# Unused bf16 products on TensorE inside the attention loop of a graph network

**Trace summary.** How to read it: one execution, slowest core, us unless ns; L and a number is a source line. 1 busy time by engine, 2 the same in 40 slices (tenths; PEclk the granted TensorE clock), 3 DMA queues, 4 the chain that set the end, 5 groups by cost and what they waited for, 6 DMA issues and landing times.

```text
span 1022.8 us, 19879 instructions
## 1 busy us (share of the span) xinstructions
PE 827.6 (81%) x4796; PEld 715.2 (70%) x4796; DVE 728.0 (71%) x2575; ACT 386.7 (38%) x1069; POOL 613.3 (60%) x597
## 2 busy tenths in 40 slices
PE   5439988987988789878897898796559899988984
PEld 2238877887877678767786787786448687776873
DVE  8738767576767666776576767765798887887853
ACT  3623233223322332233223322330676554655540
POOL 0276667666666676676666766750046667666662
PEclk9856676676667666766676667667779999999997
DMA  5894454444444444453445444530132222222221
GB/s 161 187 197 107 127 148 121 117 117 146 117 121 121 136 120 117 125 146 110 115 121 146 115 115 120 153 94 12 66 100 58 66 55 66 62 61 63 56 68 31
DMA packets 103350, 109.51 MB, mean 107 GB/s; under 512 B 36803, under 2 KB 81807, under 8 KB 103311
## 3 DMA queue, kind: packets, MB, share of 16 engines
q0 software_dynamic: 25600, 66.10, 24.0%
q1 hardware_dynamic: 77719, 43.07, 15.9%
HBM read 97.94 MB, written 11.16 MB: 107 GB/s over the span
## 4 chain that ended last, share of the span: by engine, by line
PE 36%; DMA 17%; issue 14%; POOL 12%; SPq 11%; DVE 8%; ACT 1%; DVEq 1%; POOLq 0%
PE ps_q L1728 18%; POOL kv L802 12%; DMA qwin<-q_tab 11%; PE ps_c L1712 6%; DMA kv<-hs_tab,idx 4%; SPq L561 3%; PE ps_f L1791 2%; PE ps_f L1792 2%; PE ps_c L1708 2%; SPq L575 2%; SPq L568 1%; PE ps_r L1747 1%; DVE sc L1046 1%; SPq L597 1%; SPq L577 1%
## 5 line engine op out<-in xcount | busy, mean ns | idle before, releaser
L763 POOL DMA_INDIRECT kv<-kv_tab,idx x416 | 442.7, 1064 | 243.1 <-issue 121.3
L802 POOL DMA_INDIRECT kv<-hs_tab,idx x176 | 170.2, 967 | 150.7 <-DMA hs_tab<-qkv 65.0
L1728 PE MATMUL ps_q<-qwin,ST 128*128 128x128 f32 x832 | 205.8, 429 | 60.2 <-DMA qwin<-q_tab 60.2
L1536 ACT ACTIVATE S<-iota,nloc 128x128 f32<-128x128 f32 x384 | 122.1, 389 | 319.3 <-PE ps_r L1747 319.0
L1728 PEld LDWEIGHTS ps_q<-qwin,ST 128*128 128x128 f32 x832 | 180.6, 321 | 63.6 <-issue 62.3
L1040 DVE TENSOR_TENSOR prod<-kv,ps_q 128x512 f32<-128x512 f32 (+1 forms) x128 | 74.4, 582 | 157.8 <-PE ps_q L1728 157.3
L1747 PE MATMUL ps_r<-wv,S 128*128 128x137 f32 x832 | 141.1, 336 | 0.0
L1747 PEld LDWEIGHTS ps_r<-wv,S 128*128 128x128 f32 x832 | 139.0, 248 | 0.4
L1880 PE MATMUL ps_r<-qkv,xt 128*128 128x128 f32 x800 | 92.0, 275 | 0.8 <-ACT xt L1638 0.8
L1880 PEld LDWEIGHTS ps_r<-qkv,xt 128*128 128x128 f32 x800 | 90.6, 192 | 1.1 <-issue 1.1
L1712 PEld LDWEIGHTS ps_c<-we,attr_s 128*128 128x128 f32 (+1 forms) x256 | 63.0, 321 | 28.5 <-DMA attr_s<-in_attr 20.7
(11 more groups left out here) (263 smaller groups left out, 1190.0 us busy)
## 6 DMA issues: line engine op xcount, KB each, us to landing
dloc_b<-dloc_tab SPq DMA_DIRECT2D x32, 416.0 KB, 4.5
kv<-kv_tab,idx POOLq DMA_INDIRECT x416, 2.8
attr_s<-in_attr SPq DMA_DIRECT2D x32, 192.0 KB
kv<-hs_tab,idx POOLq DMA_INDIRECT x176
kv_tab<-qkv SPq DMA_DIRECT2D x4, 640.0 KB, 3.4
x_tab<-x SPq DMA_DIRECT2D x32, 64.5 KB, 2.8
qwin<-q_tab SPq DMA_DIRECT2D x32, 64.0 KB, 3.8
xwin<-in_x SPq DMA_DIRECT2D x32, 64.0 KB
```

What stands on the lines that cost most here:

```text
L763: pool.indirect_dma_start(out=kv[:, b, t, :], out_offset=None, in_=kv_tab, in_offset=bass.IndirectOffsetOnAxis(ap=idx[:, b, t:t + 1], axis ...
L802: pool.indirect_dma_start(out=kv[:, j, t, 0:D], out_offset=None, in_=hs_tab, in_offset=bass.IndirectOffsetOnAxis(ap=idx[:, j, t:t + 1], ax ...
L1536: A.activation(S[:, b, t, :], iota[:], ACT.Abs, bias=nloc[:, g, t:t + 1] if known(g) else nloc[:, bass.ds(g, 1), t:t + 1].rearrange("p g t ...
L1728: mm = M.matmul(ps_q[c % 2][:, (t - t0) * D:(t - t0 + 1) * D], ST[:, b, t, :], qwin[:, b, :], start=True, stop=True)
```

**Timings so far.**

| what | value |
|---|---|
| median of 3 runs | 1027.81 us (1027.16 to 1029.94) |
| the profiled execution | 1025.31 us, its span 1022.8 us |
| TensorE matmul busy | 827.6 us (81%) |
| TensorE weight load busy | 715.2 us (70%) |
| VectorE busy | 728.0 us (71%) |
| ScalarE busy | 386.7 us (38%) |
| GpSimd busy | 613.3 us (60%) |
| mean granted TensorE clock | 0.756 |
| granted clock, 300 to 400 us | 0.67 |
| granted clock, 730 to 900 us | 0.94 |

**Reference program.**

```python
h = jnp.maximum(_layernorm(x), 0.0)
# layer 0: attention over the edges of each target node
Q, K, V = h @ Wq + bq, h @ Wk + bk, h @ Wv + bv            # (nodes, 8, 16)
scores = sum(Q[dst] * K[src], -1) * scale + (edge_attr @ We + be)
exp_s = exp(scores - segment_max(scores, dst)[dst])
probs = exp_s / segment_sum(exp_s, dst)[dst]
x = x + segment_sum(probs[:, :, None] * V[src], dst) @ Wo + bo
# layer 1: h1 = logmap0(relu(layernorm(x))) @ W.T + b
h = jnp.maximum(_layernorm(x), 0.0)
x = x + expmap0(segment_sum(h1[src] * (dinv[src] * dinv[dst])[:, None], dst))
```

**Change tried.** In five places of `step`, TensorE runs 4, 5, 4, 4 and 4 products of a 128x128 bf16 matrix with 512 columns of bf16. They read constant tiles and write `ps_s[1]`, and nothing reads the results. TensorE also waits once, before the first group, until the first one-hot tiles of the sources are there.

```diff
+BUSY = (4, 5, 4, 4, 4)
...
+        busy_cols = rep_hi[:].rearrange("p m t -> p (m t)")[:, 0:512]
...
+            def stay_busy(n):
+
+                for _ in range(n):
+                    M.matmul(ps_s[1][:], iota_b[:], busy_cols, start=True, stop=True)
+
...
             def step(g, b, edges=True, nodes=True, more=True):
                 if edges:
+                    stay_busy(BUSY[0])
                     query(g, b, (2, 3))
                 if nodes:
                     window_sums(g - 1, 1 - b, edges)
                 elif edges:
                     turned_front(g)
                 if edges:
+                    stay_busy(BUSY[1])
                     wait_apart(pe, s_cf, g + 1, (s_part, 1))
                     M.transpose(p_c1, c1[:, b, 0:P], ident[0:H, 0:H]).then_inc(s_cfT, 1)
...
                     mm.then_inc(s_hist, 1)
+                    stay_busy(BUSY[2])
                     pe.wait_ge(s_v2, g + 1)
                     M.transpose(p_v2, bx[:, :, 0], ident[:]).then_inc(s_v2T, 1)
+                    stay_busy(BUSY[3])
                     wait_apart(pe, s_cb, g + 1, (s_part, 1))
                     M.transpose(p_c2, c2[:, 1:P + 1], ident[0:H, 0:H]).then_inc(s_cbT, 1)
                 if edges and more:
                     query(g + 1, 1 - b, (0,))
                 if nodes:
+                    if edges and more:
+                        stay_busy(BUSY[4])
                     pe.wait_ge(s_agn, g)
                     M.transpose(ps_f[:, 0:D], agn[:], ident[:]).then_inc(s_agTp, 1)
...
                 query(0, 0, (0, 1))
+                pe.wait_ge(s_oh, 2)
                 step(0, 0, nodes=False)
```

**Estimate beforehand.** TensorE's work order and clock were taken to pace the attention loop; net 3.4 us a group, counted as 2.3 over 31 groups, saves 70 us, giving 955 us, range 900 to 1,025.

**Effect.** The kernel now needs 6.8% less time.

The kernel with the unused products takes 959.09 us (median of 8 runs, 954.0 to 962.12) against 1028.97 us before on the same chip. The ratio is 0.932, with a 95% interval from 0.930 to 0.934: 7% faster. The profiled execution has a span of 957.1 us against 1022.8, and its mean granted clock is 0.955 against 0.756.

The account below looks back on a forecast made before the run.

Parts of the forecast that it names:

- the later stage: After the attention loop: the clock already stands near 0.95 there, so nothing was to change.
- the sum: Per attention group: about 5 us saved by the clock less about 1.6 us for eight products, net 3.4 us.
- the thirteen products: In the group's half with waits: cost 2.6 us, about what TensorE waits there (0.7 for `c2`, 2 for `qwin`).
- TensorE's half of the group: From 358.1 to 368.3, TensorE alone at clock 0.50: about 10.2 us, to shrink by about 5 at 1.00.
- the eight products: On the chain, before the late queries and before `agn` is turned: cost about 1.6 us at the high clock.
- The discount: Gain per group counted as 2.3 us instead of 3.4, part turning into waits for VectorE, GpSimd and gathers.
- The way to the other side: Query and bias records hold the clock at 0.50; eight products cost 3.4 us a group, about 1,130 us; slower 0.18.

**Why the prediction was right.**

The forecast was 955 us, 70 us saved out of 1028; measured were 959.09, 69.9 us less than the kernel before on the same chip. The mechanism was right, and so was the forecast that the later stage would not change: the attention loop alone became 66.1 us shorter and the whole span 65.7. That the total came out within 4 us owes something to luck: the sum gave more and was cut by an estimate for reasons that the trace does not bear out.

- **The clock is the cause, as forecast.** The kernel before spent about two thirds of the attention loop at the lower of TensorE's levels (mean 0.67 of 2.4 GHz); with the products the loop stands at 1.00, and eight records of the query product take 1.15 us instead of 2.07. The main cause of the gain is that the waits of TensorE for VectorE's `c2` and for the transfer of `qwin` are filled, so that the clock does not fall. With only the thirteen products in that half of the group the kernel took 951.46 us; with only the other eight it took 1066.77; with all 21 but 64 columns wide, which leaves the waits open, it took 1036.61 at a clock of about 0.66 to 0.71 in the loop; in the same series the kernel before took 1027.11.
- **Short waits let the clock fall, and the length of a single one does not decide it by itself.** In the kernel before, waits for `qwin` of 1.0 to 3.4 us, each shortly behind one of 0.7 us for `c2`, were followed by a fall. With the products the wait for `qwin` fell from 55.8 to 11.4 us in all and the clock went from 0.67 to 1.00, though single waits of up to 1.66 us for `qwin` were left. The Trainium skill, "TensorE: Matmul & The Clock Gate", section "Loop structure matters more than you think", says that the loop nest decides whether the clock stays up, and names a long wait for a transfer between the products as what lets it down. The runs agree that such waits inside the loop let it fall.
- **TensorE's half of the group was sized nearly right.** The query and bias work was to shrink from 10.2 us by 5, and the eight products among it were to add 1.6, which makes about 6.8. In one group read in detail it became 7.2, of which 1.83 are the products, so that the work itself went to 5.4; over 29 groups the half went from 10.36 to 7.43 us, 2.9 us less where the sum had 3.4.
- **The thirteen products in the other half were taken as wholly hidden, and that was not quite so.** They last 1.25, 1.04 and 1.03 us as records, about 2.8 us at their pace of 0.215, and stand where waits of 0.7 us for `c2` and of about 2 for `qwin` were. The part of the group that holds them grew by 0.6 us, from 6.25 to 6.84. With twice the products the kernel took 1085.79 us: each further product cost 0.195 us of its 0.215, so the room is used up.
- **The discount had about the right size for the wrong reasons.** The sum gave 3.4 us a group and was cut to 2.3, because part of the gain was to turn into waits for VectorE, GpSimd and the gathers; the trace has 2.1 to 2.3. TensorE does wait longer for VectorE's `f` (29.4 us in all where it was 5.1), but the stretch in which it waits, from the last query record to the transposition of `f`, kept its length, 3.66 us before and 3.65 after. For the gathers there is no sign: VectorE's products of keys and queries still wait only for TensorE. What took the place of these waits is the 0.5 us that TensorE's own half fell short of the sum and the 0.6 us by which the thirteen products lengthen the other one.
- **The way to the other side did not come about.** It was that the query and bias records, ten microseconds of full work at 0.50, would hold the clock down, so that the eight products would cost twice as much and the kernel would take 1,130 us. (Twice the 1.6 us is 3.2 and not the 3.4 of that sum, which changes it by 6 us.) They fail to raise a low clock, but they mostly keep a high one: with no product among them the loop still stood at 0.91 to 0.97 between 100 and 600 us, and 7 of 29 groups fell back, to 18.5 to 20.8 us from 17.3. With the eight products among them none of the 29 groups fell back (the half with these records took 7.4 us in each), but at 0.6 us in each undisturbed group they cost a little more than they save: with the thirteen alone the ratio to the kernel before is 0.925 (0.921 to 0.928), with all 21 it is 0.932 (0.930 to 0.934).

**What to carry to other kernels.**

Where TensorE is busy and yet its records last twice what they last elsewhere, read the granted clock in stretches of a microsecond and look for the wait that stands just before it falls. Work of no use that is put into that wait can pay if the wait is about as long as the work; the same work among records that keep TensorE busy anyway adds its own duration, and here it gave back less than that. Test the places one by one and look at what TensorE waits for afterwards: when the wait is gone, further products come on top of the time.

**What the hardware showed that was not expected.**

- The query and bias records behave differently on the two levels. At 0.50 they ran with TensorE fully busy from 338 to 348 us and the clock did not rise; at 1.00 the same records let it stay up in 22 of 29 groups (the kernel with the thirteen products alone). What about them makes the difference (the columns, the f32 type, the weight load before each) was not tried.
- In the kernel with all 21 products one wait of 1.1 us for `f` in each group did not let the clock fall, nor did a single wait of 1.66 us for `qwin` (up to 206.13 us). In the kernel before, waits of 0.72 and 1.00 us close behind each other, at 397 and 398 us, were followed by a fall at about 399.9.
- Four products of 512 columns could bring the clock from 0.50 back to 1.00 within about 3 us in one group (from 314.23 to 317.46) and in the next one did not (from 333.41, with query records at 337.02 still taking 2.06 us). In the kernel that had only the eight products, the clock came back early in 11 of 29 groups; what tells them from the other 18 was not found.
